# A two-layer transformer kernel on one core: a reworked fill, with bulk loads issued by ScalarE instead of SyncE

**Profile.** How to read it: one execution, slowest core, us unless ns; L and a number is a source line. 1 busy time by engine, 2 the same in 40 slices (tenths; PEclk the granted TensorE clock), 3 DMA queues, 4 the chain that set the end, 5 groups by cost and what they waited for, 6 DMA issues and landing times.

```text
span 716.6 us, 13429 instructions
## 1 busy us (share of the span) xinstructions
PE 680.3 (95%) x4759; PEld 356.4 (50%) x4759; DVE 459.4 (64%) x1079; ACT 351.5 (49%) x673; POOL 289.5 (40%) x323
## 2 busy tenths in 40 slices
PE   4989999999999869999989999999999999999996
PEld 2444322433543343334444445776676566676553
DVE  1548776765778869885445445866578765476553
ACT  0422667356245435546575652877364363843221
POOL 3431232122433322334441546155685534454553
PEclk9999999999999979999977999999999999999999
DMA  5378220412100432100400405122465720122210
GB/s 123 92 151 196 67 68 3 86 51 63 45 15 1 66 71 63 30 16 22 74 17 16 118 31 91 45 84 75 119 142 120 156 72 16 48 74 55 65 45 15
DMA packets 32250, 48.44 MB, mean 68 GB/s; under 512 B 5409, under 2 KB 19749, under 8 KB 30601
## 3 DMA queue, kind: packets, MB, share of 16 engines
q1 hardware_dynamic: 32184, 47.59, 28.7%
HBM read 39.60 MB, written 7.87 MB: 66 GB/s over the span
## 4 chain that ended last, share of the span: by engine, by line
PE 56%; DMA 1%; DVE 1%; SPq 1%; issue 1%; ACT 1%; POOL 1%; POOLq 0%; ACTq 0%; DVEq 0%
PE y_ps L1334 14%; PE room L1181 9%; PE room L1183 7%; PE room L1182 7%; PE side L1271 4%; PE room L1255 2%; PE side L1278 2%; PE room L1285 2%; PE room L1173 1%; DMA ks<-k_dram 1%; PE room L1230 1%; PE room L1233 1%; PE room L1296 1%; PE room L1206 1%; PE room L1309 1%
## 5 line engine op out<-in xcount | busy, mean ns | idle before, releaser
L840 POOL TENSOR_TENSOR hid_w<-hid,cw_all 128x512 f32<-128x512 f32 x128 | 165.0, 1290 | 171.8 <-DVE hid L1136 123.6
L1049 DVE TENSOR_REDUCE M<-room 128x1 f32<-128x384 f32 (+1 forms) x256 | 147.8, 618 | 47.9 <-PE room L1233 46.8
L932 ACT ACTIVATE probs<-room 128x512 f32<-128x512 f32 (+1 forms) x256 | 127.3, 545 | 68.3 <-PE room L1255 67.7
L957 ACT ACTIVATE silu<-room 128x512 f32<-128x512 f32 x136 | 81.4, 598 | 158.8 <-PE room L1183 149.9
L1181 PE MATMUL room<-h_hi,w_hi 128*128 128x512 f32 x272 | 155.5, 572 | 2.6 <-issue 1.6
L1127 DVE SCALAR_TENSOR_TENSOR silu<-silu,room 128x512 f32<-128x512 f32 x136 | 93.2, 686 | 100.1 <-ACT silu L957 99.0
L1334 PE MATMUL y_ps<-hid_w,w_dn 128*128 128x512 f32 x272 | 142.1, 605 | 1.6 <-POOL hid_w L840 1.2
L1136 DVE TENSOR_TENSOR hid<-silu,room 128x512 f32<-128x512 f32 x128 | 87.8, 686 | 32.6 <-PE room L1183 29.0
L1183 PE MATMUL room<-h_hi,w_lo 128*128 128x512 f32 x272 | 108.6, 399 | 0.0
L1182 PE MATMUL room<-h_lo,w_hi 128*128 128x512 f32 x272 | 108.4, 398 | 0.0
L813 POOL TENSOR_SCALAR_AFFINE_SELECT probs<-probs 128x512 f32<-128x512 f32 x64 | 40.7, 636 | 121.8 <-ACT probs L932 121.7
(11 more groups left out here) (136 smaller groups left out, 686.2 us busy)
## 6 DMA issues: line engine op xcount, KB each, us to landing
cw_all<-cw_dram SPq DMA_DIRECT2D x64, 256.0 KB, 3.6
w_raw<-wexp SPq DMA_DIRECT2D x17, 256.0 KB, 3.2
qs<-q_dram SPq DMA_DIRECT2D x32, 128.0 KB
q_dram<-q_parts SPq DMA_DIRECT2D x16, 192.0 KB, 3.6
k_dram<-k_parts SPq DMA_DIRECT2D x16, 192.0 KB, 2.8
ks<-k_dram SPq DMA_DIRECT2D x16, 192.0 KB
w_dn<-wexp SPq DMA_DIRECT2D x17, 128.0 KB, 2.8
qs<-q_dram SPq DMA_DIRECT2D x32, 64.0 KB
```

The source lines that it names most:

```text
L840: pool.tensor_tensor(hid_w[:, unit(j, n) % HOLD, :], hid[:, n % 2, :], cw_all[:, i % RING, :], ALU.mult).then_inc(f_hw, 1)
L932: act.activation(prob[:, i % 2, n % 4, lo:hi], into[:, lo:hi], ACT.Exp, scale=SCALE).then_inc(taking("scores", n, j), 1)
L957: act.activation(silu[:, n % 2, :], home("g", n, j)[:], ACT.Tanh, scale=0.5).then_inc(f_th, 1)
L1049: dve.reduce_max(M[:, t, pair, half:half + 1], into[:, lo:hi], AX.X).then_inc(taking("max", n, j), 1)
```

**Timings so far.**

| | before |
|---|---|
| time, median of 3 runs | 723.3 us (722.42 to 723.96) |
| time of the profiled execution | 718.35 us |
| its span in the profile | 716.6 us |
| granted TensorE clock, mean | 0.98 |
| busy: PE (TensorE) | 680.3 us, 95% |
| busy: DVE (VectorE) | 459.4 us, 64% |
| busy: ACT (ScalarE) | 351.5 us, 49% |
| busy: POOL (GpSimd) | 289.5 us, 40% |

**Task.**

```python
def layer(x, c, wmod, attention, experts):
    mod = (silu(c) @ wmod).reshape(4, 6, 1, 128)
    sa, ca, ga, sb, cb, gb = (mod[:, i] for i in range(6))
    ga = (2 * (ga >= 0) - 1) * maximum(abs(ga), 0.25)      # gb likewise
    h = layernorm(x) * (1 + ca) + sa
    x = x + ga * attention(h)      # 16 heads of 8; layer 0: band of +-256 keys, layer 1: windows of 64
    h = layernorm(x) * (1 + cb) + sb
    return x + gb * experts(h)     # top 2 of 8 experts, hidden 256; layer 0 also has a shared expert
```

**Change tried.** Five things change in the beginning, and the scheduler's numbers with them.

- Only the first modulation (layer 0, ahead of the attention) is made before the first norm; the others and the gates become steps of the order (`mod_rest`, `gates`, `gate_store`, `gate_load`), behind the first k store.
- The stacks are loaded in six DMAs of 16 rows each for q and for k, and job 0's in two groups of four pairs (`LOADS`), each with its own semaphore.
- The maxima go from the transposed tile to the stack by six DMAs inside SBUF for each phase; the store to DRAM goes.
- The rows of ones under the k stack come from a memset of the whole stack instead of four DMAs.
- The first weights, the later weights and biases (19 DMAs, `rest_load`), the tokens of batch rows 2 and 3 (`x_load`) and the expert weights (`w_load`, 34 DMAs with their waits) are issued by ACT, in the order of its other steps.

The matmuls without use now fill 0.6 of a foreseen gap (of a gap of 2 us or more, all but 0.8 us).

```diff
+LOADS = [2, 1, 1, 1, 1, 1, 1, 1]
-    mT=..., m_store=("SP", 0.1, 0.1, 2.5), m_load=("SP", 0.2, 0.2, 2.5),
+    mT=..., m_load=("SP", 2, 2, 2.5),
-    w_load=("SP", 0.2, 0.2, 2.5),
+    w_load=("ACT", 0.9, 0.9, 2.5),
+    rest_load=("ACT", 6, 6, 3), x_load=("ACT", 0.5, 0.5, 2.5),
-BEGIN = 14
+BEGIN = {"norm": 6, "mod": 6.5}
+SHARE = 0.6
+LONG = 2
-SOONER = dict(start=[185, -148, 51, -289, -353, -64, -455, -120],
+SOONER = dict(start=[10, -7, -16, -205, 10, 20, 32, 5],
...
-            n = int((t - at) / SPIN)
+            gap = t - at
+            n = int((SHARE * gap if gap < LONG else gap - (1 - SHARE) * LONG) / SPIN)
...
         def _(sp):
+            sp.dma_start(cT_sb[:, 0, :], cT[0]).then_inc(s_c, 16)
             sp.dma_start(X[:, 0], xs[:, 0]).then_inc(s_x[0], 16)
-            for l in range(LAYERS):
-                sp.dma_start(cT_sb[:, l, :], cT[l]).then_inc(s_c[l], 16)
-                sp.dma_start(wmod_sb[:, l, :, :].rearrange("p j f -> p (j f)"), wmod[l]).then_inc(s_c[l], 16)
...
-                    sp.dma_start(ks[i][r:r + PARTS, :, :].rearrange("p a s -> p (a s)"), ones_b).then_inc(s_ones, 16)
+            sp.dma_start(wmod_rows[:, 0, 0:2 * D], wmod[0][:, 0:2 * D]).then_inc(s_wm, 16)
+            sp.dma_start(wq_sb[0][:], wq[0]).then_inc(s_w0, 16)
+            sp.dma_start(bq_sb[0][:], bq[0]).then_inc(s_w0, 16)
             sp.dma_start(X[:, 1], xs[:, 1]).then_inc(s_x[1], 16)
...
+            def load_stack(sp, to, src, rows, j, n, first, other, stored):
+                if n == 0:
+                    if j >= STACKS:
+                        scores_read(sp, j - STACKS)
+                    else:
+                        sp.wait_ge(s_one[j], 1)
+                    sp.wait_ge(stored, upto(j, DMA2, 32))
+                for half in range(2):
+                    for k, row in enumerate(rows):
+                        r = ROWS * half + 2 * HD * k
+                        sp.dma_start(to[r:r + 2 * HD, loads(j, n), :],
+                                     src[half, row:row + 2 * HD, loads(j, n), :]).then_inc(other if j else first[n], 16)
...
+                elif name == "mod_load":
+                    sp.dma_start(wmod_rows[:, 0, 2 * D:6 * D], wmod[0][:, 2 * D:6 * D]).then_inc(s_wm2, 16)
+                    sp.dma_start(wmod_rows[:, 1, :], wmod[1]).then_inc(s_wm2, 16)
...
-                elif name == "m_store":
-                    sp.dma_start(m_dram[rows_of(j, n), :], mT[0:MROWS // PHASES[j], :]).then_inc(s_mw, 16)
                 elif name == "m_load":
-                        sp.dma_start(qs[j % STACKS][r:r + PARTS, pairs_of(j, n), :], src[half]).then_inc(s_mr, 16)
+                        for c in range(PARTS):
+                            r0, r1 = (PARTS * half + c) * n_pairs, ROWS * half + TOP + c
+                            sp.dma_start(qs[j % STACKS][r1:r1 + 1, pairs_of(j, n), :], mT[r0:r0 + n_pairs, :]).then_inc(s_mr, 16)
...
         def _(act):
+            act.dma_start(cT_sb[:, 1, :], cT[1]).then_inc(s_c, 16)
+            for dst, src in ((wk_sb, wk), (bk_sb, bk), (wv_sb, wv)):
+                act.dma_start(dst[0][:], src[0]).then_inc(s_w0, 16)
...
+                elif name == "rest_load":
+                    for k in range(LAYERS):
+                        for dst, src in ((wo_sb, wo), (router_sb, router)):
+                            act.dma_start(dst[k][:], src[k]).then_inc(s_w, 16)
...
+                elif name == "w_load":
+                    k = EXPERTS[0] * l + n
+                    e = expert_of(l, HC * n)
+                    src = wexp[l][:, e * (UP + DOWN):(e + 1) * (UP + DOWN)]
+                    if k >= 2:
+                        act.wait_ge(s_wlo, k - 1)
+                    act.dma_start(w_raw[:, k % 2, :], src[:, 0:UP]).then_inc(s_wd[k % 2], 16)
+                    if l == 1:
+                        act.wait_ge(f_dn, unit(B - 1, HC * (e + 2)))
+                    act.dma_start(w_dn[:, e, :], src[:, UP:UP + DOWN]).then_inc(s_wdn[e], 16)
...
         def _(dve):
+            dve.memset(ks[0][:].rearrange("p a s -> p (a s)"), 1.0).then_inc(s_one[0], 1)
...
+                if name == "modT":
+                    wait_filled(dve, "mod", 0, 0)
+                    mod_ps = home("mod", 0, 0)
+                    dve.tensor_copy(modT[:, 0, 0, 0, :], mod_ps[:, 0:B])
+                    dve.tensor_scalar(modT[:, 0, 0, 1, :], mod_ps[:, B:2 * B], 1.0, None,
+                                      ALU.add).then_inc(taking("mod", 0, 0), 1)
...
         def _(pe):
+                elif name == "mod":
+                    pe.wait_ge(s_cact, 1)
+                    pe.wait_ge(s_wm, 16)
+                    for k in range(2):
+                        mm = pe.matmul(into[:, B * k:B * k + B], wmod_sb[:, 0, k, :], c_act[:, 0, :], start=True, stop=True)
+                    mm.then_inc(filling(name, n, j), 1)
...
+                    if n * LOADS[j] % N_MAX[l] == 0:
+                        wait_loaded(pe, j, n * LOADS[j] // N_MAX[l])
```

More of the change, by code:

```diff
@@ L53 @@
 VALUES = 3
+LATER = [(0, 1), (1, 0), (1, 1)]
+GATES, GATES_T = 64, 384
 N_MAX = [T * PAIRS, T]
@@ L75 @@
     max=("PE", 0.45, 1, 0.2), take=("DVE", 0.65, 0.7, 0.1), split_max=("DVE", 2.1, 2.1, 0.1), max_T=("PE", 0.3, 0.3, 0.2),
-    mT=("ACT", 0.6, 0.6, 0.2), m_store=("SP", 0.1, 0.1, 2.5), m_load=("SP", 0.2, 0.2, 2.5),
+    mT=("ACT", 0.6, 0.6, 0.2), m_load=("SP", 2, 2, 2.5),
     scores=("PE", 0.3, 1, 0.2), exp=("ACT", 0.6, 1.25, 0.2), cut=("POOL", 0.7, 0, 0.1), pv=("PE", 0.9, 1.1, 0.2),
@@ L85 @@
     down=("PE", 0.87, 0.87, 0.2), y=("ACT", 0.6, 0.6, 0.2), y_T=("PE", 0.45, 0.45, 0.2), out=("DVE", 0.75, 0.75, 0.1),
-    out_store=("SP", 0.1, 0.1, 2.5), w_load=("SP", 0.2, 0.2, 2.5),
+    out_store=("SP", 0.1, 0.1, 2.5), w_load=("ACT", 0.9, 0.9, 2.5),
     w_hi=("ACT", 0.6, 0.6, 0.2), w_lo=("POOL", 1.3, 1.3, 0.1))
-MOVED = dict(q_store=384, k_store=384, q_load=768, k_load=768, m_store=48, m_load=48, cw_store=16, cw_load=256,
+MOVED = dict(mod_load=640, gate_load=512, rest_load=800, x_load=256, q_store=384, k_store=384, q_load=700, k_load=700, m_load=48, cw_store=16, cw_load=256,
              out_store=256, w_load=384)
 PACE = 150
-BEGIN = 14
-PATIENCE = 0.05
+BEGIN = {"norm": 6, "mod": 6.5}
+PATIENCE = {"PE": 0.05, "DVE": 0.05, "ACT": 0.05, "POOL": 0.05, "SP": 0.05}
 SPIN = 0.23
+SHARE = 0.6
+LONG = 2
 STAGE_OF = {name: stage for stage, names in dict(
-    start="norm xh xT hT q q_hi q_rest q_mid q_low q_store q_load k k_hi k_rest k_mid k_low k_store k_load v v_copy bias fold", max="max take split_max max_T mT m_store m_load",
-    exp="scores exp cut pv oT", out="out_T att att_T attT project gated",
+    start="mod modT mod_load mod_rest gates gate_store gate_load rest_load x_load norm xh xT hT q q_hi q_rest q_mid q_low q_store q_load k k_hi k_rest k_mid k_low k_store k_load v v_copy bias fold", max="max take split_max max_T mT m_load",
+    exp="scores exp cut pv oT zero", out="out_T att att_T attT project gated",
     route="r_norm r_xh r_xT r_hT logits top gap route cw_T cwT cw_store",
@@ L136, in end @@
             return (name, count[JOBS[j - back][0]] - 1, j - back) if j >= back else None
-        add(("norm", 0, j), ("out", 0, j - B) if l else None, prior("xh"))
+        add(("norm", 0, j), ("out", 0, j - B) if l else ("x_load", j, 0) if j > 1 else None, prior("xh"))
         chain(j, "xh xT hT", [("norm", 0, j), prior("xT")])
-        after["hT", 0, j] += [x for x in (prior("q"), prior("k"), prior("v")) if x]
+        after["hT", 0, j] += [("modT", 0, 0)] + [x for x in (prior("q"), prior("k"), prior("v")) if x]
         for w in "qk":
@@ L152, in followers @@
         for n in range(N_MAX[l]):
-            add(("max", n, j), *[("q_load", 0, j), ("k_load", 0, j), last_T] if n == 0 else [("max", n - 1, j)],
+            add(("max", n, j), last_T if n == 0 else ("max", n - 1, j),
+                *[(f"{w}_load", n * LOADS[j] // N_MAX[l], j) for w in "qk" if n * LOADS[j] % N_MAX[l] == 0],
                 ("take", 2 * (n - LEAD) + 1, j) if n >= LEAD else None)
@@ L174, in followers @@
                     add(("exp", k, j), ("scores", i, j), ("exp", k - 1, j) if k else end("exp", [2 * x for x in N_SCORE]),
+                        ("gate_store", 0, 0) if j == 0 and k == 0 else ("zero", 0, B - 1) if j == B and k == 0 else None,
                         ("pv", n - 2, j) if n >= 2 else end("pv", [N_PV[0] - 1 + n, N_PV[1] - 1 + n]))
@@ L191, in followers @@
         chain(j, "r_xh r_xT r_hT logits top gap route cw_T cwT cw_store", [("r_norm", 0, j), prior("r_xT")])
-        after["r_hT", 0, j] += [x for x in (prior("h_lo"),) if x]
+        after["r_hT", 0, j] += [x for x in (prior("h_lo"), ("gates", 0, 0)) if x]
+        after["logits", 0, j].append(("rest_load", 0, 0))
         after["cwT", 0, j] += [x for x in (prior("cw_store"),) if x]
@@ L231, in followers @@
             add(("w_lo", k, j), ("w_hi", k, j), weights("w_lo", k - 1))
+    add(("zero", 0, B - 1), ("pv", N_PV[0] - 1, B - 1))
+    add(("mod", 0, 0))
```

(114 more changed lines are left out.)

190 lines of the change are left out of this document (60 added, 130 removed).

**Predicted.** The prediction took the beginning's latency chain, then dense TensorE, to bound the kernel. Early start 19 plus maxima 1, less VectorE 3 and ACT 2, gave 15 us off 723.3: 708 us, from 699 to 718 us.

**Outcome.** The edit saved 5.9% of the run time.

The changed kernel takes 679.83 us (median of 4 runs, 677.67 to 681.04) where the kernel before takes 722.86 us (4 runs, 718.44 to 723.96). The ratio is 0.9412, with a 95% interval of 0.9365 to 0.9460: 5.9% or 43 us faster, against 15 us that were forecast. The profiled execution of the changed kernel took 681.04 us with a span of 679.3 us, that of before 718.35 us with 716.6 us, so the two traces differ by 37.3 us. The profiled execution of before was one of its quicker ones: beside the experiments that kernel took 716.07 to 727.16 us, with a mean granted clock of 0.969 to 0.979.

What follows compares the result with a forecast made beforehand.

Steps and rivals of the forecast that it cites:

- the new order: Whole kernel: the scheduler's new order has an effect the forecast can't see; no term in the sum.
- the maxima inside SBUF: Each phase: maxima lose one trip through DRAM, worth perhaps 1 us where the first exponentials wait.
- the issues by ACT: Beginning and expert loads: some 29 us of issues on ACT, mostly in its gaps; 2 us charged for delayed exponentials or tanh.
- the early start: Beginning, before the first score matmul at 50.35 us: a chain of latencies wholly on the path, together about 19 us saved.
- 11 us from the norm: Beginning: with a third of one layer's load, the first norm starts at about 7.5 instead of 18.62 us.
- 8 us from the stacks: From q store to first score matmul: 19.2 us shrink to 11 us, with half of the pairs awaited and fewer loads competing.
- 3 us that VectorE would give back: First score work: VectorE, already busy, takes over norms and splits of later jobs, costing about 3 us.
- waits for the stacks and spins: Until 50.35 us: TensorE can start no pass over the scores; the spins get no term in the sum.
- dense, 95% busy: Behind the beginning: TensorE is 95% busy on the page, so what starts sooner should end sooner.
- The danger that the forecast named: ACT stands at expert-load waits, holding up TensorE's exponentials and tanh; all issues land on the path: 735 us; slower 0.05.

**Why the prediction was right in its direction and wrong in its size.**

The main cause: TensorE sets the time, and the change took 43 us off its path through three parts that nearly add up, 41 us of the 43.

| part | how it was measured | us |
|---|---|---|
| score work begins 20 us sooner | holding the first tokens back, so that score work began 18.7 us later: 679.8 to 695.7 us | 15.8 |
| 157 useless matmuls in place of 271 | the old rule in the same order: 679.8 to 695.6 us | 15.8 |
| the rest: the new order, the loads in halves, the maxima inside SBUF, the issues by ACT | both of these undone at once: 713.5 us, ratio 0.9868 to before | about 9 |

The forecast of 15 us had only the first of them: its sum put nothing on the second, nothing on the new order, and 1 us of gain less 2 us of cost on the other parts of the third. A condition stands over all three: the scheduler's offsets had to be found anew for the new beginning. With the old offsets, but with the early start and the fewer useless matmuls in place, the kernel took 718.4 us, and almost nothing of the gain was left.

**The early start: right.** The forecast had 11 us from the norm and 8 us from the stacks, 19 us together, less 3 us that VectorE would give back: 16 us. Measured, the first score matmul came 20.4 us sooner (50.35 to 29.91 us), from the q store to it there were 11.0 us as estimated, and score work that began 18.7 us later cost 15.8 us, so that 2.9 us were taken up. That it was VectorE that took them up was not tested. With the late start the first expert matmul was still 19.3 us later (161.1 against 141.8 us), so the 2.9 us were made up behind it, not in the first score work, where the forecast had put VectorE's share.

**The useless matmuls: the step that failed.** The forecast wrote that TensorE "waits for the stacks and spins" and gave the new rule for the spins no term in its sum: it took them for filling of time that was lost anyway. But they stand as fixed work in TensorE's own program, at the sizes of gaps that the scheduler foresaw. Where the real gap is shorter, the next useful matmul waits behind them: where 90 were added to the first gap, the matmul behind them started 4.2 us after its operand had been written (26.2 to 30.41 us). With the old rule the first expert matmul came at 159.1 us, with the new rule and the very same order at 141.8 us. The row that would have given the term was on the page of the kernel before: 271 of these matmuls, 71.9 us busy. The forecast took TensorE for dense, 95% busy, but without them its 608.3 us are 85% of the span. Of the 71.9 us, 48.3 us lie behind the first score matmul and ahead of the first expert (useless matmuls alone in that stretch: length, their busy time on PE and PEld, clock, DMA share, GB/s):

```profile
50.35:157.80 107.45, 48.30 (x173) 14.89 (x173) 1.00 0.36 83
```

The changed kernel has 25 us less of them than before, and about 16 us came out at the end. All engines until the first expert matmul, before and then after:

```profile
0.00:157.80 157.80, 142.26 (x857) 58.36 (x857) 97.48 (x257) 70.83 (x138) 45.59 (x74) 1.00 0.43 95
...
0.00:141.80 141.80, 129.39 (x813) 50.37 (x814) 108.74 (x273) 74.74 (x148) 47.52 (x76) 0.99 0.44 104
```

Less the useless matmuls (71.9 and 46.7 us), TensorE was busy for 70.3 us of the 157.8 us before, and for 82.7 us of the 141.8 us after: more useful work in less time, by all parts of the change together.

**The new order: named and not priced.** This is the second step that failed. The forecast said that it couldn't see the effect of the new order, and put it at nothing; with the rest of the third part it was worth about 9 us. It can't be priced alone: in the old beginning the new offsets with the new rule gave 722.8 us, no gain, and the old offsets in the new beginning lost 38.5 us. What a misfit costs was read from that last run: 22.9 us more idle time of TensorE, the longest wait after the beginning 5.04 us for the maxima on their way into the stack, and 16.6 us more busy time for the same useful work, as the granted clock fell to 0.50 (1.2 in place of 2.4 GHz) around such gaps and its mean was 0.958 in place of 0.988.

**The issues by ACT: charged 2 us, worth nothing.** The forecast put 29 us of issues on ACT and charged 2 us for those that delay its compute. With the later weights, the tokens of two batch rows and the expert weights issued by SyncE again, at the same places of the order, the kernel took 682.0 us against 679.8, ratios 0.9400 and 0.9412 to before. ACT had no compute between 29.9 and 39.9 us, while the 13 later loads went out from 27.98 to 34.2 us. The 34 expert loads took ACT 15.5 us in all, 0.46 us each in place of the 0.6 us of the one row that the forecast went by. The danger that the forecast named, ACT standing at the waits of the expert loads and holding up TensorE, did not come: TensorE's idle time in the whole kernel is 28.0 us, less than the 36.3 us before.

**The maxima inside SBUF: credited 1 us, not shown.** From the end of the copy of the transposed maxima to the first score matmul that uses them there were 10.0 us before (67.99 to 78.00) and 12.6 us after (46.72 to 59.28). One trip is gone, but the six DMAs take SyncE 3.77 us to issue, and the order had other work in between. TensorE's one wait for the maxima, 1.7 us before, is gone after; but with the old offsets TensorE waited 5.8 us for them, so the order has its part in that. No run tested this part alone.

What stays open is how the last 9 us divide, and the 2 us that the parts undone together cost more than one by one. The run with the first two parts undone at once (713.5 us), beside the kernel before, has 23.7 us more of useless matmuls, but 15.2 us less idle time and 12.7 us less of other busy time at a clock of 0.994, so less waiting shows in it, which points to the order; the halved loads, the maxima and the issues were not undone in it one by one.

**What to carry to other kernels.**

Filler on an engine that runs its program in order is work like any other: count it, multiply by its time, and ask in which stretch the engine could have gone on without it; if its size comes from a forecast of gaps, it holds ready work back wherever the real gap is shorter. And take it out of an engine's busy share before calling the engine dense. When a tuned static order gets a new beginning or new steps, search its priorities again before judging the change: here the same change was worth 0.7% with the old offsets and 5.9% with new ones. When a change has several parts, undo each in the final kernel with the order held, and then two together; here that told parts that add from a part that only pays with the others.

**What the runs showed of the hardware.**

The granted clock fell behind single waits of a few us. In the kernel before, TensorE waited 3.59 us for a norm's output at 255 us, and the windows from there read:

```profile
256.00:260.00 4.00, 1.34 (x4) 0.73 (x4) 3.90 (x13) 1.66 (x4) 1.84 (x3) 0.71 0.53 130
260.00:264.00 4.00, 2.92 (x11) 2.59 (x11) 1.27 (x12) 1.41 (x2) 1.26 (x1) 0.50 0.24 68
264.00:268.00 4.00, 4.00 (x15) 2.00 (x15) 1.00 (x7) 1.24 (x3) 0.00 (x0) 0.51 0.04 12
```

In the old order this took back part of what fewer useless matmuls gave. Until the first expert matmul the clock was 1.00 with 271 of them (the row to 157.80 us above), and with 160, the new rule in an otherwise unchanged kernel, 0.95, with a wait of 4.43 us that ended at 140.72 us:

```profile
0.00:152.20 152.20, 127.94 (x746) 51.02 (x746) 96.41 (x260) 70.86 (x138) 45.78 (x74) 0.95 0.45 98
```

Behind it both had 0.97. In the new order the mean clock was 0.988 with 157 of them and 0.990 with 272: the extra 115 bought 0.002 of clock, and the kernel took 15.8 us longer. A wait isn't the only thing ahead of a fall: in the changed kernel's first 10 us of score work the clock is 0.83 though TensorE is busy for 9.85 us; just before the fall it ran 20 small matmuls of the modulation (32.95 to 35.6 us), and whether these are the cause is not shown.

The clock column isn't to be trusted at the very beginning. In the changed kernel the first 12 useless matmuls took 5.08 us, 0.42 us each, while 13 in one piece at 20.50 us took 2.97 us, which less the last one's 0.38 us is 0.216 us for each of the other 12. Yet the column shows full speed for both, as in the row from 5 to 10 us:

```profile
20.50 2.97 PE L1216 MATMUL y_ps<-ident_b 128*128 128x512 bf16 x13
```

```profile
5.00:10.00 5.00, 3.98 (x12) 2.04 (x13) 3.13 (x19) 0.99 (x3) 1.68 (x4) 1.00 0.22 58
```

The Trainium skill (TensorE: Matmul & The Clock Gate, "Wait — 56ns, not 53.3ns?") gives 426.7 ns for 512 columns at 1.2 GHz and 215.7 ns at 2.4 GHz. The trace agrees with both, so the first ones ran at the lower clock.
